# A two-layer graph network: five groups gathered from x itself, and twelve table chunks made inside the edge loop

### What is the reference?

```python
messages = relu(x[dst] @ Wp + x[src] @ Wq + edge_attr @ Wc + b)   # 200000 x 128
aggregated = segment_sum(messages, dst, num_segments=6250)
x = layernorm(x + update(x, aggregated))
```

### What does the change do?

The first five groups (`RAW`) gather rows of `x` by the unshifted source index, transpose them on TensorE, multiply them by `Wq` and write the product over the gathered rows. Gathers of groups 5 to 9 still take `tabQ`. One chunk of `tabP` (`UPFRONT`) is made ahead of the loop, and the other twelve inside it, one every three groups (`SPACED`), with a ring of two slots, in banks 3 and 7. Until group 42 (`ROWS_FREE`) SyncE waits for the first chunk alone; the flag also checks that those groups' windows lie in it. The second loads of edge features and destinations move behind the store of the first chunk, the two memsets of the accumulator go from GpSimd to VectorE, and the checks are no longer spread among the chunks.

```diff
+RAW = 5
+UPFRONT = 1
+SPACED = 3
+ROWS = [2 + SPACED * (c - UPFRONT) for c in range(NC)]
+ROWS_FREE = ROWS[-1] + 7
+ROWS_TOP = sum(n for _, n in CH[:UPFRONT]) * P - W
+def rows_due(g, after):
+    c = ROWS.index(g - after) if g - after in ROWS else 0
+    return c if c >= UPFRONT else None
...
+        def raw_gathers(e):
+            for g in range(RAW):
+                for j in range(J):
+                    e.indirect_dma_start(Q[:, g, j, :], None, a["x0"],
+                                         bass.IndirectOffsetOnAxis(ap=srcR[:, g * J + j:g * J + j + 1], axis=0)).then_inc(f_q[g], 16)
...
         def start_sync(e):
+            e.dma_start(srcR[:, :], a["srcL"][:, 0:RAW * J]).then_inc(s_rr, 16)
...
-            for k in range(R_EA):
-                ea_load(e, k)
-                bc_load(e, k)
+            ea_load(e, 0)
+            bc_load(e, 0)
...
-            pieces_sync(e, 0, p0["lo"])
+            pieces_sync(e, 0, 0, UPFRONT, p0["lo"])
+            ea_load(e, 1)
+            bc_load(e, 1)
...
+        def raw_copy(e, r):
+            e.wait_ge(s_rt, r + 1)
+            if r >= 2:
+                e.wait_ge(s_rp, r - 1)
+            e.copy(xg[:, r % 2, :], RTB[r % 2][:, :]).then_inc(s_xg, 1)
+        def raw_rows(e, r):
+            e.wait_ge(s_rp, r + 1)
+            e.tensor_copy(Q[:, r, :, :].rearrange("p j d -> p (j d)"), RPB[r % 2][:, :]).then_inc(s_raw, 1)
+        def raw_products(e, r):
+            e.wait_ge(f_q[r], 16 * J)
+            if r >= 2:
+                e.wait_ge(s_xg, r - 1)
+            for j in range(J):
+                last = e.transpose(RTB[r % 2][:, j * P:(j + 1) * P], Q[:, r, j, :], ident[:, :])
+            last.then_inc(s_rt, 1)
+            if r >= 2:
+                e.wait_ge(s_raw, r - 1)
+            e.wait_ge(s_xg, r + 1)
+            for j in range(J):
+                last = e.matmul(RPB[r % 2][:, j * D:(j + 1) * D], xg[:, r % 2, j * P:(j + 1) * P], wq[0], start=True, stop=True)
+            last.then_inc(s_rp, 1)
...
         def start_gpsimd(e):
...
-            for t in range(2):
-                e.memset(AC[:, t, :], 0.0).then_inc(s_ac, 1)
+            e.memset(top[:, 0:ROWS_FREE], float(ROWS_TOP)).then_inc(s_lim, 1)
+            e.wait_ge(s_rr, 16)
+            raw_gathers(e)
             e.wait_ge(s_ix, 4)
             stored(e, s_tabQ[0])
-            gathers(e, 0, 0, PF)
+            gathers(e, 0, RAW, PF)
...
         def start_vector(e):
...
-            pieces_vector(e, 0, p0["hi"], p0["r"], p0["mid"], p0["lo"], checks)
+            for r in range(3):
+                raw_rows(e, r)
+            bases_to_rows()
+            pieces_vector(e, 0, 0, UPFRONT, p0["hi"], p0["r"], p0["mid"], p0["lo"])
+            e.memset(AC[:, 1, NT // 2:NT], 0.0).then_inc(s_ac, 1)
+            raw_rows(e, 3)
+            offsets()
+            for r in range(4, RAW):
+                raw_rows(e, r)
+            checks()
+            e.wait_ge(s_vt, 1)
+            e.tensor_scalar(flagI[:, :], bank[7][0:1, 0:1], 0.0, None, ALU.is_equal).then_inc(s_fl, 1)
...
         def start_tensor(e):
...
-            pieces_tensor(e, 0, p0["c"], p0["lo"], vote)
+            for r in range(3):
+                raw_products(e, r)
+            pieces_tensor(e, 0, 0, UPFRONT, p0["c"], p0["lo"])
+            for r in range(3, RAW):
+                raw_products(e, r)
             e.wait_ge(s_k, 2)
+            e.wait_ge(s_flag, 1)
+            e.matmul(bank[7][0:1, 0:1], ones[:, 0:1], vsum[:, :], start=True, stop=True).then_inc(s_vt, 1)
...
         def fast_sync(e):
...
                     if i == 0:
+                        for c in range(UPFRONT):
+                            e.wait_ge(s_tabP[0][c], 16)
+                        e.wait_ge(s_z, 32)
+                    if i == ROWS_FREE:
                         stored(e, s_tabP[0])
-                        e.wait_ge(s_z, 32)
...
         def fast_tensor(e):
+            def rows_product(c):
+                b, n = CH[c]
+                if c >= UPFRONT + 2:
+                    e.wait_ge(p0["lo"], c - 1)
+                e.matmul(row_bank(c), onesb[0:3, :], bias(0, n), start=True, stop=False)
+                for k in range(n):
+                    last = e.matmul(row_bank(c)[:, k, :], XT[:, (b + k) * P:(b + k + 1) * P], wp[0], start=False, stop=(k == n - 1))
+                last.then_inc(p0["c"], 1)
...
         def fast_scalar(e):
+            def rows_hi(c):
+                n = CH[c][1]
+                e.wait_ge(p0["c"], c + 1)
+                if c < UPFRONT + R_U:
+                    for h in range(UPFRONT):
+                        e.wait_ge(s_tabP[0][h], 16)
+                else:
+                    e.wait_ge(s_tabP[0][(c - R_U) % R_PT], 16 * ((c - R_U) // R_PT + 1))
+                e.copy(fP3[:, c % R_U, 0:n, 0:D], row_bank(c)).then_inc(p0["hi"], 1)
+            def rows_mid(c):
+                e.wait_ge(p0["r"], c + 1)
+                e.copy(fP3[:, c % R_U, 0:CH[c][1], D:2 * D], row_bank(c)).then_inc(p0["mid"], 1)
+            def rows_store(c):
+                e.wait_ge(p0["lo"], c + 1)
+                e.dma_start(node_rows(tabP[0], c), fP3[:, c % R_U, 0:CH[c][1], :]).then_inc(s_tabP[0][c % R_PT], 16)
```

More of the change, by code:

```diff
@@ L117, in build @@
         flagI = sb("flagI", [1, 1], I32)
-        stat = sb("stat", [P, 5])
-        vio = sb("vio", [P, 5])
+        stat = sb("stat", [P, 6])
+        vio = sb("vio", [P, 6])
+        srcR = sb("srcR", [P, RAW * J], I32)
         vsum = sb("vsum", [P, 1])
@@ L156, in build @@
         P3, at = carve(NBIG - R_PT * 4 * 192, [R_PT, 4, 3 * D], BF16)
+        xg, at = carve(NBIG - (R_PT - UPFRONT) * 4 * 192, [2, J * D])
+        top, at = carve(at, [64])
         PT, at = carve(NBIG - R_PT * 4 * D, [R_PT, 4 * D])
@@ L204, in build, with pieces_tensor @@
         PBK = [bank[i] for i in (4, 5, 0, 1)]
[L206 to L209, removed]
+        def pieces_tensor(e, l, c0, c1, p_c, p_lo):
+            for c in range(c0, c1):
+                b, n = CH[c]
                 if c >= len(PBK):
@@ L225, in p_piece, with pieces_scalar @@
             return P3[:, c % R_PT, 0:CH[c][1], h * D:(h + 1) * D]
-        def pieces_scalar(e, l, p_c, p_hi, p_r, p_mid):
-            for i in range(NC + 1):
-                if i < NC:
+        def pieces_scalar(e, l, c0, c1, p_c, p_hi, p_r, p_mid):
+            for i in range(c0, c1 + 1):
+                if i < c1:
                     e.wait_ge(p_c, i + 1)
@@ L234, in pieces_scalar, with pieces_vector @@
                 c = i - 1
-                if c >= 0:
+                if c >= c0:
                     e.wait_ge(p_r, c + 1)
                     e.copy(p_piece(c, 1), p_bank(c)).then_inc(p_mid, 1)
[L239 to L243, removed]
+        def pieces_vector(e, l, c0, c1, p_hi, p_r, p_mid, p_lo):
+            for i in range(c0, c1 + 1):
+                if i < c1:
                     e.wait_ge(p_hi, i + 1)
@@ L246, in pieces_vector, with pieces_sync @@
                 c = i - 1
-                if c >= 0:
+                if c >= c0:
                     e.wait_ge(p_mid, c + 1)
                     e.tensor_tensor(p_piece(c, 2), p_bank(c), p_piece(c, 1), ALU.subtract).then_inc(p_lo, 1)
-        def pieces_sync(e, l, p_lo):
-            for c, (b, n) in enumerate(CH):
+        def pieces_sync(e, l, c0, c1, p_lo):
+            for c in range(c0, c1):
+                n = CH[c][1]
                 e.wait_ge(p_lo, c + 1)
@@ L270, in gathers @@
                                          bass.IndirectOffsetOnAxis(ap=srcE[0:p, g, j:j + 1], axis=0)).then_inc(f_q[i % R_Q], 16)
+        def raw_gathers(e):
[3 more added lines that the diff above has]
+                                         bass.IndirectOffsetOnAxis(ap=srcR[:, g * J + j:g * J + j + 1], axis=0)).then_inc(f_q[g], 16)
+        s_rr, s_rt, s_xg, s_rp, s_raw = (sem(n) for n in ("s_rr", "s_rt", "s_xg", "s_rp", "s_raw"))
         s_id, s_cst, s_wq, s_src, s_wl, s_row, s_dst, s_bas, s_cb, s_xn, s_z, s_zero, s_lim, s_ac, s_fl, s_ix, s_wr = (
@@ L315, in start_sync @@
                 e.dma_start(t[NP:NT, :], zero[:, :].bitcast(BF16)).then_inc(s_z, 16)
-            pieces_sync(e, 0, p0["lo"])
+            pieces_sync(e, 0, 0, UPFRONT, p0["lo"])
+            ea_load(e, 1)
+            bc_load(e, 1)
+        RTB, RPB = (bank[5], bank[3]), (bank[0], bank[1])
+        def raw_copy(e, r):
[19 more added lines that the diff above has]
+            last.then_inc(s_rp, 1)
         def start_scalar(e):
@@ L332, in start_scalar @@
                 q_store(e, c)
+            for r in range(3):
+                raw_copy(e, r)
             stored(e, s_tabQ[0])
             e.dma_start(wall[:, D:NLATE], a["wall"][:, D:NLATE]).then_inc(s_wr, 16)
-            pieces_scalar(e, 0, p0["c"], p0["hi"], p0["r"], p0["mid"])
+            pieces_scalar(e, 0, 0, UPFRONT, p0["c"], p0["hi"], p0["r"], p0["mid"])
+            for r in range(3, RAW):
+                raw_copy(e, r)
             e.wait_ge(s_wl, 16)
@@ L371, in link @@
```

(81 more changed lines are left out.)

### Where does the old version spend its time?

How to read it: one execution, slowest core, us unless ns; L and a number is a source line. 1 busy time by engine, 2 the same in 40 slices (tenths; PEclk the granted TensorE clock), 3 DMA queues, 4 the chain that set the end, 5 groups by cost and what they waited for, 6 DMA issues and landing times.

```text
span 4770.8 us, 47149 instructions
## 1 busy us (share of the span) xinstructions
PE 3396.6 (71%) x16877; PEld 3174.2 (67%) x16877; DVE 1613.4 (34%) x4002; ACT 591.1 (12%) x1012; POOL 2967.8 (62%) x3157
## 2 busy tenths in 40 slices
PE   4777777677777777777747777776777767777777
PEld 4666667666676666766736666666676666666667
DVE  3333333333333333333423332333333222333323
ACT  1111111111111111111111111111111111111111
POOL 5666666666666666666556666666666666666663
PEclk6555555555555555555655555555555555555555
DMA  5433334434344333434324333333434333333432
GB/s 204 131 116 116 116 116 118 120 116 119 116 122 121 117 118 116 126 114 127 118 86 128 116 116 118 115 117 117 119 116 118 116 118 118 118 117 118 117 118 86
DMA packets 291199, 567.95 MB, mean 119 GB/s; under 512 B 166726, under 2 KB 186673, under 8 KB 265996
## 3 DMA queue, kind: packets, MB, share of 16 engines
q1 hardware_dynamic: 173928, 344.29, 22.0%
q0 software_dynamic: 100032, 205.00, 16.3%
q10 hardware_dynamic: 16996, 15.57, 1.0%
HBM read 545.14 MB, written 19.45 MB: 118 GB/s over the span
## 4 chain that ended last, share of the span: by engine, by line
PE 59%; issue 24%; another core or an unknown queue 12%; DVE 3%; DMA 1%; ACT 0%; DVEq 0%; SPq 0%; ACTq 0%
PE bank L966 25%; PE bank L980 23%; PE bank L971 7%; DVE BIG L1195 1%; DMA BIG<-in_dstR 1%; PE bank L914 1%; PE bank L920 1%; DVE AC L497 1%; PE bank L884 0%; PE bank L925 0%; PE bank L895 0%; PE bank L938 0%; DVE BIG L1185 0%; DVE AC L1213 0%
## 5 line engine op out<-in xcount | busy, mean ns | idle before, releaser
L269 POOL DMA_INDIRECT Qr<-tabQ,srcE x3126 | 2954.2, 945 | 1749.1 <-issue 892.7
L980 PE MATMUL bank<-BIG 128*128 128x42 f32 x6252 | 1448.9, 386 | 702.0 <-issue 699.5
L980 PEld LDWEIGHTS bank<-BIG 128*128 128x128 f32 x6252 | 1414.0, 314 | 732.1 <-issue 729.4
L966 PE MATMUL bank<-wall,BIG 128*128 128x128 f32 x6252 | 1593.4, 422 | 306.2 <-issue 290.2
L966 PEld LDWEIGHTS bank<-wall,BIG 128*128 128x128 f32 x6252 | 1386.8, 317 | 366.0 <-issue 365.4
L1195 DVE TENSOR_TENSOR BIG<-bank,Qr 128x512 f32<-128x512 f32 (+1 forms) x782 | 535.3, 685 | 1739.2 <-remote 1531.8
L1099 ACT ACTIVATE BIG<-BIG 128x512 f32<-128x512 f32 (+1 forms) x782 | 492.1, 629 | 3800.3 <-DVE BIG L1195 3160.0
L971 PE MATMUL bank<-BIG 126*128 126x128 bf16 x3126 | 516.4, 301 | 253.2 <-issue 235.5
L971 PEld LDWEIGHTS bank<-BIG 126*128 126x128 bf16 x3126 | 381.8, 142 | 323.8 <-issue 252.4
L1114 DVE TENSOR_TENSOR BIG<-bank,BIG 126x512 bf16<-126x512 f32 x782 | 533.0, 682 | 102.0 <-DMA BIG<-in_dstR 58.1
L1213 DVE TENSOR_TENSOR AC<-AC,bank 128x84 f32 (+1 forms) x782 | 166.8, 213 | 1177.4 <-remote 848.6
(11 more groups left out here) (112 smaller groups left out, 562.7 us busy)
## 6 DMA issues: line engine op xcount, KB each, us to landing
BIG<-in_eaT SPq DMA_DIRECT2D x194, 1024.0 KB
BIG<-in_dstR SPq DMA_DIRECT2D x194, 504.0 KB
Qr<-tabQ,srcE POOLq DMA_INDIRECT x3126
BIG<-tabP SPq DMA_DIRECT2D x782, 31.5 KB
tabP<-BIG SPq DMA_DIRECT2D x12, 384.0 KB
tabQ<-BIG ACTq DMA_DIRECT2D x17, 256.0 KB, 5.7
tabP<-BIG ACTq DMA_DIRECT2D x11, 384.0 KB
X<-in_xN SPq DMA_DIRECT2D x1, 3136.0 KB
```

The source lines that it names most:

```text
L269: e.indirect_dma_start(Q[0:p, i % R_Q, j, :], None, tabQ[l][:, :], bass.IndirectOffsetOnAxis(ap=srcE[0:p, g, j:j + 1], axis=0)).then_inc(f ...
L966: e.matmul(bank[i % R_C][:, j * D:(j + 1) * D], f_eaT[:, k % R_EA, (g % LQ * J + j) * P:(g % LQ * J + j + 1) * P], wc[l], start=(j == 0), ...
L980: last = e.matmul(bank[4 + i % 2][:, 0:W], M[:, i % R_M, j, :], S[:, i % R_S, j, :], start=(j == 0), stop=(j == n - 1))
```

### How fast was the old version?

| | |
|---|---|
| time, median of 3 runs | 4816.66 us (4815.61 to 4824.11) |
| the profiled execution: time, span | 4772.6 us, 4770.8 us |
| mean granted TensorE clock | 0.535 |
| PE busy | 3396.6 us (71%) |
| POOL busy | 2967.8 us (62%) |
| DVE busy | 1613.4 us (34%) |
| ACT busy | 591.1 us (12%) |
| moved by DMA | 567.95 MB, 119 GB/s |

### Faster or slower?

The kernel needs nearly the same time, 0.31% less.

| | before | after |
|---|---|---|
| time, median of 14 runs each | 4815.96 us | 4799.23 us |
| lowest to highest | 4804.95 to 4825.53 us | 4782.84 to 4814.72 us |
| ratio, 95% interval | | 0.9969, 0.9959 to 0.998 |
| profiled execution: span | 4770.8 us | 4795.3 us |

The change takes 0.31% off, 14.9 us (4815.96 x 0.0031; 10 to 20 us by the interval). Its groups of the steady loop are quicker than after's (1206 against 1182 gathers between 400 and 2200 us). So the time is taken from the timed runs, and the traces only for what happens in them and in what order.

The account below looks back on a forecast made before the run. The prediction took the start, mostly waits ahead of the flag, as what the change acts on: 40 us sooner minus 15 us for chunks in the loop is 25, so 4816.7 - 25 = 4792 us, range 4766 to 4824.

Parts of the forecast that it names:

- The direction and the range: Whole kernel: faster, 4766 to 4824 us; chance of faster by over 0.2% 0.70, within 0.2% 0.16.
- The size, 25 us: Whole kernel: 40 us from the sooner loop start minus 15 us for chunks in the loop, giving 4792 us.
- The loop starts at 52 to 57 us, 40 us sooner: Start phase: first edge matmul at 52 to 57 us instead of 95.2, about 40 us sooner.
- Its terms, 30, 12 to 15 and 8.8: Start phase: raw gathers end near 30 us, then products, checks and vote 12 to 15, then 8.8 to first matmul.
- The long stops between the chunks of the destination table: Ahead of the flag: the scalar engine's waits of 20.6 and 9.4 us go, with one chunk left there.
- The raw gathers: Start phase: 20 gathers at 1.25 us are 25 us; begun at about 5 us, they end near 30.
- from the flag to the first matmul: End of the start phase: 8.8 us from the flag's writing to the first edge matmul, as before the change.
- products, checks and vote: Start phase, behind the raw gathers: products, bounds checks and the vote take about 12 to 15 us, an estimate.
- ScalarE's stops of 20.6 and 9.4 us: Start before the change: the scalar engine waits for an earlier store from the four-slot ring, 20.6 and 9.4 us.
- The twelve chunks cost half of their 30 us of TensorE time, 15 us: Edge loop: twelve chunks at 2.54 us are 30 us of TensorE; part falls into its pauses, half is charged.
- What the loop starts sooner, it ends sooner: Edge loop: the sum counts the whole 40 us of sooner start as time saved.
- The slower kernel that the prediction feared: Loop's two-slot ring: ten store waits about 6 us each beyond slack, plus 30 us matmuls: 4867 us; slower by over 0.2%: 0.14.

### Why the change gave 15 us and not 25

The direction and the range were right. The size, 25 us, was put together from two terms that were each off, in opposite directions, and from a step that doesn't hold in this kernel. The loop started 17 us less early than forecast and the chunks cost 15 us less; that these nearly cancel is luck.

**"The loop starts at 52 to 57 us, 40 us sooner."** (Its terms, 30, 12 to 15 and 8.8, add up to 51 to 54.) It started at 72.0 us in place of 95.2, 23 us sooner; in four other traces with the same start it came at 73.5 to 80.9. The long stops between the chunks of the destination table went as foreseen. The raw gathers ended at 28.6 us, as forecast (near 30), and from the flag to the first matmul it took 6.6 us (8.8 forecast). The term that was mis-sized lies between: products, checks and vote, "about 12 to 15 us", took 36.8, until the flag was written at 65.4. Two things are in it. First, the raw gathers, which the sum placed beside the load of x and the stores of the source table as if they cost those nothing, delayed them: the last copy of the source table came at 38.0 us instead of 19.9. With the raw gathers and their products taken out again it came at 18.4 us, and the first edge matmul at 45.0 us. The memsets that had moved to VectorE were not the reason: with them put back on GpSimd, the last copy came at 43.1 us and the loop started later still, at 88.8. Second, from that last copy to the flag it took 27.4 us, most of it work of VectorE, and still 21.0 (18.4 to 39.4) without the raw gathers.

```profile
0.00:20.00 20.00, 9.41 (x64) 9.09 (x64) 9.35 (x4) 2.45 (x3) 15.38 (x43) 1.00 0.90 327
20.00:40.00 20.00, 8.82 (x46) 7.91 (x46) 7.15 (x12) 2.77 (x5) 6.60 (x7) 0.57 0.39 134
38.00:65.40 27.40, 12.38 (x79) 10.07 (x77) 21.48 (x41) 4.33 (x8) 18.78 (x18) 0.73 0.73 247
```

(Stretches of the changed kernel: length, busy time and instructions of PE, PEld, DVE, ACT and POOL, granted clock, DMA share, GB/s.) By which means gathers hold up the other engines' work at the start stays open; the DMA engines were busy 90% of the first 20 us, but only 39% of the next 20. One stop can't be put down to a DMA that was awaited. ScalarE's third copy of the source table waits in the code for TensorE's product of the sixth chunk alone. The 56 matmuls of the first seven chunks had ended by 14.2 us, and the copy ran at 32.0, 3.4 us after the last raw gather's record:

```profile
5.95 8.29 PE L207 MATMUL bank<-wall,XT 128*128 128x128 f32 x56 [5.95 <-DMA XT<-in_xT]
...
32.02 0.59 ACT L379 COPY BIG<-bank 128x512 f32<-128x512 f32 x1 [17.05 <-remote]
```

So the prediction's reading that ScalarE's stops of 20.6 and 9.4 us among the chunks of the destination table, before, were waits for a store isn't shown either: the trace names no releaser for them, and a stop of 17 us came here with no store to wait for.

**"The twelve chunks cost half of their 30 us of TensorE time, 15 us."** They cost nothing that can be measured. With their matmuls left out (the bias alone was written) the kernel took 4739.3 us, with every product made twice 4740.4 us, and the kernel before took 4762.1 us beside them. Those two kernels are 43 us of busy TensorE apart. The trace of the kernel before had said so: one stretch of 100 us held 378 matmuls and 70 gathers, another 347 and 69. Charging half against it was caution without a row behind it.

**"What the loop starts sooner, it ends sooner."** The sum took this for granted, and it is the step that failed. With the raw gathers out, the loop started 50 us sooner than before and the kernel ended 8.6 us sooner (2 to 15). At 320 us it had done forty groups, as many as the kernel before, which began at 95 us.

**The main cause** of the measured outcome is that the gathers of the edge loop set its pace, and a start phase is worth what it puts the stream of gathers ahead. With one gather in four left out of every group, and the same matmuls at a granted clock of 0.50 in the steady loop as before, the kernel took 3711 us, where the kernel before took 4764 beside it: 1.37 us for each of 770 gathers. GpSimd's own busy time isn't it: a memset of 0.65 us ahead of every group's gathers, 0.65 x 772 = 500 us in all, left the kernel at 4757 us, 7 us below the one before. TensorE's isn't either, by the two kernels 43 us apart.

So the change's gain is to be read from the gather stream. Before, it began at 25.7 us and then stood 22.4 us with its ring full, until the loop began; after, it began at 3.8 us, stood 12.8 us until the source table was stored and 7.6 us with a full ring. The 41st gather started 23.2 us sooner, the 300th 18.5 us sooner, and the time fell by 14.9 us (10 to 20). The lead at the 41st gather alone is no measure either, as the kernel without raw gathers shows. The leads over the trace of before, in us, from one trace each:

| the changed kernel with | first edge matmul at | 41st gather sooner by | 300th | 1001st | time less by |
|---|---|---|---|---|---|
| the chunks' matmuls left out of the loop | 79.8 | 15.4 | 12.8 | 11.9 | 24 (16 to 32) |
| the chunks' matmuls made twice | 75.5 | 19.7 | 19.1 | 17.8 | 27 (17 to 38) |
| a memset ahead of every group's gathers | 73.5 | 21.1 | 17.0 | 12.0 | 7 (one run) |
| the raw gathers left out | 45.0 | 20.8 | 6.3 | 7.3 | 9 (2 to 15) |
| the accumulator's memsets on GpSimd | 88.8 | 6.4 | 4.0 | 7.1 | 8 (0 to 16) |

The earliest loop start has one of the smallest gains. The lead of the gathers, once the loop has run for some hundred us, sorts the first two kernels from the last two; within each pair the times don't differ clearly, and the single run says nothing at this size. So the pace is shown by the kernel with fewer gathers; that the head start is worth the lead of the gathers fits these five traces, but rests on differences of some 15 us. Why the kernel without raw gathers lost 14.5 us of its lead between the 41st and the 300th gather isn't shown.

The Trainium skill, in "Perfetto Trace Analysis", section "DMA Instruction — SWDGE (GPSIMD)", states that the profile's end of such an instruction is when the descriptors are written and not when the data has moved. The traces agree. In the trace of before a gather's record is 0.94 us long, and in the window that follows a burst's last record, which ended at 330.92 us, GpSimd is idle and the DMA still moves 44 GB/s: in 1.5 us that is 66 KB, one gather's 128 rows of 512 bytes:

```profile
329.50:331.00 1.50, 0.00 (x0) 0.29 (x1) 0.00 (x0) 0.00 (x0) 1.12 (x2) 0.50 0.17 44
331.00:332.50 1.50, 0.46 (x2) 0.37 (x2) 0.00 (x0) 0.00 (x0) 0.00 (x0) 0.50 0.16 44
332.50:334.00 1.50, 0.37 (x2) 0.21 (x3) 0.16 (x1) 0.00 (x0) 0.00 (x0) 0.50 0.00 0
334.00:335.50 1.50, 1.50 (x8) 1.50 (x9) 1.50 (x5) 0.63 (x1) 0.70 (x1) 0.50 0.10 23
```

What it is in a gather that holds the loop isn't shown: its bytes, its 128 rows, the signal that it has landed, or what its traffic does to the others. The kernel with one gather less in four changes all of them at once. TensorE, too, goes slow in the stretches where the gathers run on, with matmuls 0.7 or 1.4 us apart that wait for nothing the profile shows, and comes back when the burst is over; whether the gathers do that to it was not tried alone. Two of its rows, from the end of a burst in the kernel before:

```profile
307.44 0.23 PE L980 MATMUL bank<-BIG 128*128 128x42 f32 x1 [1.17 <-issue]
308.14 0.43 PE L980 MATMUL bank<-BIG 128*128 128x42 f32 x1 [0.47 <-issue]
```

The slower kernel that the prediction feared, at 4867 us from waits for the chunk stores ahead of the ReLU, did not come; the time fell. ScalarE did stand ahead of four of the twelve chunks' first copies, where the wait is, 25.9 us in all and 8.0 at most. For the first of the four the only store to wait for was one from ahead of the loop; what ended the other waits the trace doesn't name.

```profile
ACT BIG L1167 <- remote: 25.9, 4, 8.0
```

### What carries over to other kernels?

Before a stage's head start is counted as time saved, find which stream paces the stage, and ask how many of its items are done at each moment; a start that doesn't put that stream ahead is mostly given back, 41 of 50 us here. Two stretches that show more work at an unchanged pace (378 matmuls against 347, with 70 and 69 gathers) say that the work is free there, and it should be charged so. An engine that is 62% busy by its records can still carry the stream that decides: take one item in four out, and see whether the time goes with it.

### What did the runs show of the hardware?

- The loop breathes. In the kernel before, from 122 to 354 us, every four groups took 23.6 us: 16 gathers 1.25 us apart, then GpSimd idle for 3.9 us. TensorE ran three groups of such a cycle at 4.02 us each and took 11 to 12 us over the fourth, at a granted clock of 0.50 throughout. Later most bursts are of 12 or 16 gathers. VectorE went on 2.9 us after the last gather's record ended: here with the addition of gathered rows, ahead of which it had stood 9.02 us.

```profile
306.41 0.94 POOL L269 DMA_INDIRECT Qr<-tabQ,srcE  x1 [0.30 <-issue]
...
310.29 0.69 DVE L1195 TENSOR_TENSOR BIG<-bank,Qr 128x512 f32<-128x512 f32 x1 [9.02 <-remote]
...
311.25 0.94 POOL L269 DMA_INDIRECT Qr<-tabQ,srcE  x1 [3.89 <-DVE BIG L1195]
```

- The same code, the kernel before, took 4816 us in one set of runs and 4762 in another, 1.1% apart, more than three times what the change brings; in a third set, on another chip than the second, it took 4764 (one run). What makes the first set slower isn't shown. Only times taken beside each other could show the change.
- The start of one code isn't the same twice. In the traces of the five kernels that have the changed kernel's start, the first edge matmul came between 72.0 and 80.9 us.
